# Local attention: dividing the probabilities before they are turned, with the values as the stationary operand

**Profile.** One profiled execution on the slowest core, in us unless ns is written; L12 is line 12 of the kernel. 1 busy time (PEld: TensorE's weight loads), 2 busy tenths in 40 slices (PEclk: granted clock), 3 DMA queues, 4 the chain that ended last, 5 costly groups with the idle time before them and its releaser, 6 DMA issues.

```text
span 291.4 us, 4438 instructions; the slowest of 8 cores (286.8 to 291.4 us)
## 1 busy us (share of the span) xinstructions
PE 254.9 (87%) x1425; PEld 172.0 (59%) x1425; DVE 193.0 (66%) x520; ACT 156.8 (54%) x414; POOL 101.9 (35%) x143
## 2 busy tenths in 40 slices
PE   5996899898897788989889988988898988998895
PEld 2483365796464445765467636863586556664683
DVE  1556992224822489747985599649975798569863
ACT  2341893334422158634983488527863588248841
POOL 3047000000201079205940297008900593039500
PEclk9799997999977999999999999999999999999999
DMA  7999999103700000000000900072004500000000
GB/s 166 190 325 347 281 291 290 45 0 105 261 0 0 0 2 2 1 2 0 0 2 7 358 0 2 0 241 127 0 0 153 213 0 3 0 0 3 0 2 10
DMA packets 3623, 24.98 MB, mean 86 GB/s; under 512 B 656, under 2 KB 1296, under 8 KB 2192
## 3 DMA queue, kind: packets, MB, share of 16 engines
q1 hardware_dynamic: 3456, 24.44, 26.8%
q10 hardware_dynamic: 144, 0.26, 0.3%
HBM read 24.63 MB, written 0.07 MB: 85 GB/s over the span
## 4 chain that ended last, share of the span: by engine, by line
PE 41%; DVE 29%; issue 16%; POOL 6%; ACT 4%; DMA 1%; POOLq 0%; DVEq 0%
DVE diff_own_keys L1748 5%; PE banks L158 5%; PE banks L1474 4%; DVE diff_own_keys L1765 4%; PE banks L1574 3%; PE banks L1508 3%; PE banks L919 3%; DVE diff_own_keys L1756 3%; DVE diff_own_keys L1754 3%; PE banks L929 2%; DVE k_norm L1774 2%; DVE ssq L1732 2%; PE banks L1397 2%; PE banks L1492 2%; PE banks L1438 2%
## 5 line engine op out<-in xcount | busy, mean ns | idle before, releaser
L194 POOL TENSOR_TENSOR ln_rstd<-ln_var_eps,minus_half 128x1 f32<-128x1 f32 x12 | 6.6, 548 | 125.2 <-DVE ln_var_eps L190 125.2
L1651 ACT ACTIVATE prob<-banks,exp_bias,rn 128x128 f32<-128x128 f32 x96 | 36.1, 458 | 3.4 <-DVE exp_bias L1790 3.0
L158 PE MATMUL banks<-band_bf,ident_bf 128*128 128x512 bf16 x132 | 37.7, 414 | 0.0
L1438 PE MATMUL banks<-own_kT,qT 128*128 128x256 f32 x96 | 26.8, 395 | 3.1 <-ACT qT L1632 2.7
L1367 POOL TENSOR_TENSOR rn<-ssq_floor,minus_half 128x4 f32<-128x4 f32 x24 | 29.0, 1209 | 0.5
L1358 POOL TENSOR_TENSOR rn<-ssq_floor,minus_half 128x4 f32<-128x4 f32 x24 | 24.9, 1038 | 2.0
L1474 PE MATMUL banks<-v,probT 128*128 128x65 f32 x192 | 24.5, 271 | 0.8 <-ACT probT L1659 0.8
L1474 PEld LDWEIGHTS banks<-v,probT 128*128 128x128 f32 x192 | 23.8, 192 | 2.3 <-issue 1.9
L1438 PEld LDWEIGHTS banks<-own_kT,qT 128*128 128x128 f32 x96 | 16.3, 189 | 13.7 <-ACT qT L1632 8.2
L1341 POOL TENSOR_SCALAR ssq_floor<-ssq 128x8 f32<-128x8 f32 (+1 forms) x30 | 8.1, 270 | 37.2 <-DVE ssq L1737 34.8
L158 PEld LDWEIGHTS banks<-band_bf,ident_bf 128*128 128x128 bf16 x132 | 14.1, 109 | 11.4 <-issue 4.1
(11 more groups left out here) (253 smaller groups left out, 549.0 us busy)
## 6 DMA issues: line engine op xcount, KB each, us to landing
w_local<-in_w_local SPq DMA_DIRECT2D x4, 2585.5 KB, 22.3
moe_weights_in_out<-in_w_local SPq DMA_DIRECT2D x2, 2585.5 KB, 11.6
moe_weights_in_out<-in_moe_w SPq DMA_DIRECT2D x4, 1024.0 KB, 17.2
layer_vectors<-in_layer_vectors SPq DMA_DIRECT2D x1, 1152.0 KB, 23.8
w_taylor<-in_w_taylor SPq DMA_DIRECT2D x2, 512.0 KB, 8.1
w_cross<-in_w_cross SPq DMA_DIRECT2D x1, 514.0 KB, 24.2
w_diff<-in_w_diff SPq DMA_DIRECT2D x1, 384.0 KB, 7.1
vectors<-in_vectors SPq DMA_DIRECT2D x1, 324.5 KB, 10.8
```

Of the source, the lines that this page charges most:

```text
L158: self.nc.tensor.matmul(self.bank[bank][:, :], self.identb[:, :], self.maskb[:, :], start=True, stop=True)
L1438: last = nc.tensor.matmul(self.scores[k][:, h * S:(h + 2) * S], self.qT[g % 2][:, c, :], self.kz[g % 2][:, c, :, :], start=False, stop=(h ...
L1651: last = nc.scalar.activation(core.prob[g][:, h * S:(h + 1) * S], self.scores[k][:, j * S:(j + 1) * S], ACT.Exp, bias=self.nb[k % 2][:, j: ...
```

**Old kernel.**

| | us |
|---|---|
| median of 3 runs | 293.58 |
| lowest and highest | 293.41, 294.06 |
| span of the slowest core in the profiled execution | 291.4 |
| TensorE busy in it | 254.9 (87%) |
| VectorE busy | 193.0 (66%) |
| ScalarE busy | 156.8 (54%) |
| GpSimd busy | 101.9 (35%) |
| one local layer, from one first projection to the next (227.02 to 258.21) | 31.2 |

**Computes.**

```python
def attn_layer(x, Wqkv, qs, ksc, Wo):
    q, k, v = split(x @ Wqkv)                     # 16 heads of 64
    q, k = l2norm(q) * qs, l2norm(k) * ksc        # then rotated and scaled
    sim = einsum('bhwie,bhwje->bhwij', q, k) * 8.0
    sim = where(mask, -max, sim)                  # a band of 33 keys
    attn = softmax(sim, -1)
    out = einsum('bhwij,bhwje->bhwie', attn, v)
    return out.reshape(b, n, 1024) @ Wo
for i in range(6):
    x = attn_layer(shift_tokens(x), ...) + x
    x = ffn_layer(shift_tokens(x), ...) + x
```

**Modification.** The exponentials also write the sum of each row. VectorE inverts that sum and multiplies the probabilities by it in SBUF, ahead of the turn. The value product takes v (64 columns of a head) as stationary operand and the turned probabilities as moving operand, and writes even heads to partitions 0 to 63 and odd heads to 64 to 127, so that it comes out as yT, which one store for each part takes to SBUF. The column of ones is no longer read in the local layers. y, its turns and their banks go. The order of the calls changes as shown.

```diff
@@ -1242,8 +1242,7 @@
 
     P_BY_DVE, P_BY_ACT = (1, 2), (0, 3, 4)
 
-    TURNS = [(0, 4, 1), (4, 2, 2), (6, 1, 3), (7, 1, 4)]
-    NT = len(TURNS)
+    Y_BY_DVE, Y_BY_ACT = (1, 4), (0, 2, 3)
 
     def __init__(self, core, ln, moe_w, moe_h, diff_kz):
         self.core, self.nc, self.ln = core, core.nc, ln
@@ -1265,21 +1264,21 @@
-        self.rz = [core.sb(f"rz{i}", [P, G]) for i in range(2)]
+        self.z, self.rz = ([core.sb(f"{n}{i}", [P, G]) for i in range(NG)] for n in ("row_sums", "rz"))
...
@@ -1428,7 +1426,7 @@
                 pe.wait_ge(self.exp_ready, p0 + k - 1)
             else:
 
-                pe.wait_ge(self.y_ready, p0 + 1)
+                y_stored(0)
             nc.tensor.matmul(self.scores[k][:, 0:n * S], core.identb[:, :], core.maskb[:, 0:n * S], start=True,
                              stop=False)
             pe.wait_ge(self.q_stored, n0 + g + 1)
@@ -1445,6 +1443,12 @@
             else:
                 pe.wait_ge(self.p_act, len(self.P_BY_ACT) * l + self.P_BY_ACT.index(k) + 1)
 
+        def y_stored(k):
+            if k in self.Y_BY_DVE:
+                pe.wait_ge(self.yT_dve, len(self.Y_BY_DVE) * l + self.Y_BY_DVE.index(k) + 1)
+            else:
+                pe.wait_ge(self.yT_act, len(self.Y_BY_ACT) * l + self.Y_BY_ACT.index(k) + 1)
+
         def turn_p(k):
             first, n = self.PARTS[k]
             if k < 2:
@@ -1452,7 +1456,7 @@
                 pe.wait_ge(self.t_ready, n0 + k + 1)
             else:
                 p_stored(k - 2)
-            pe.wait_ge(self.exp_ready, p0 + k + 1)
+            pe.wait_ge(self.pn_ready, p0 + k + 1)
             for h in range(first, first + n):
                 last = nc.tensor.transpose(self.turned_p(k)[:, (h - first) * S:(h - first + 1) * S],
                                            core.prob[h // G][:, h % G * S:(h % G + 1) * S], ident)
@@ -1464,50 +1468,28 @@
 
                 pe.wait_ge(self.t_ready, n0 + k + 3)
             elif k == 3:
-                pe.wait_ge(self.y_ready, p0 + 2)
+                y_stored(1)
             else:
 
                 pe.wait_ge(self.exp_ready, p0 + (4 if k == 2 else 5))
             pe.wait_ge(self.v_stored, 2 * l + first // 8 + 1)
             p_stored(k)
             for h in range(first, first + n):
-                last = nc.tensor.matmul(self.out[k][:, (h - first) * VWF:(h - first + 1) * VWF],
-                                        core.probT[h // G][:, h % G * S:(h % G + 1) * S], core.v[:, h, :], start=True,
-                                        stop=True)
+                rows, c = slice(h % 2 * HD_F, (h % 2 + 1) * HD_F), (h - first) // 2
+                last = nc.tensor.matmul(self.out[k][rows, c * S:(c + 1) * S], core.v[:, h, 0:HD_F],
+                                        core.probT[h // G][:, h % G * S:(h % G + 1) * S], start=True, stop=True)
             last.then_inc(self.out_ready, 1)
 
-        def turn_y(i):
-            first, n, part = self.TURNS[i]
-
-            if i == 0:
-                pe.wait_ge(self.q_stored, n0 + NG)
-            elif i == 1:
-                pe.wait_ge(self.k_stored, n0 + NG)
-            elif i == 2:
-                pe.wait_ge(self.yT_dve, 2 * l + 1)
-            else:
-                pe.wait_ge(self.yT_act, 2 * l + 1)
-            pe.wait_ge(self.y_ready, p0 + part + 1)
-            for c in range(n):
-                last = nc.tensor.transpose(self.ybank[i % 2][:, c * S:(c + 1) * S],
-                                           core.y[:, (first + c) * P:(first + c + 1) * P], ident)
-            last.then_inc(self.y_turned, 1)
-
-        def output(*chunks):
-            for c in chunks:
-                if c == 0:
-
-                    pe.wait_ge(self.exp_ready, p0 + 3)
-                    pe.wait_ge(self.yT_dve, 2 * l + 1)
-                elif c == self.TURNS[1][0]:
-                    pe.wait_ge(self.yT_act, 2 * l + 1)
-                elif c == self.TURNS[2][0]:
-                    pe.wait_ge(self.yT_act, 2 * l + 2)
-                elif c == self.TURNS[3][0]:
-                    pe.wait_ge(self.yT_dve, 2 * l + 2)
+        def output(k):
+            first, n = self.PARTS[k]
+            if k == 0:
+
+                pe.wait_ge(self.exp_ready, p0 + 3)
+            y_stored(k)
+            for c in range(first // 2, (first + n) // 2):
                 last = nc.tensor.matmul(self.o[:, 0:D], core.yT[:, c * P:(c + 1) * P],
                                         self.wl(l, "o")[:, c * D:(c + 1) * D], start=(c == 0), stop=(c == QC - 1))
-            if chunks[-1] == QC - 1:
+            if k == self.NP - 1:
                 last.then_inc(self.o_ready, 1)
 
         project_first(1)
@@ -1539,19 +1521,15 @@
         values(1)
         turn_p(2)
         turn_p(3)
-        turn_y(0)
+        output(0)
         turn_p(4)
         values(2)
+        output(1)
         values(3)
-        output(0, 1)
         values(4)
-        turn_y(1)
-        turn_y(2)
-        output(2, 3)
-        turn_y(3)
-        output(4, 5)
-        output(6)
-        output(7)
+        output(2)
+        output(3)
+        output(4)
         core.keep_clock(1, ATTN_DUM)
 
     def ffn_tensor(self, pe, l):
@@ -1649,7 +1627,8 @@
             for j in range(n):
                 h = first % G + j
                 last = nc.scalar.activation(core.prob[g][:, h * S:(h + 1) * S], self.scores[k][:, j * S:(j + 1) * S],
-                                            ACT.Exp, bias=self.nb[k % 2][:, j:j + 1], scale=self.rn[g][:, h:h + 1])
+                                            ACT.Exp, bias=self.nb[k % 2][:, j:j + 1], scale=self.rn[g][:, h:h + 1],
+                                            accum_out=self.z[g][:, h:h + 1])
             last.then_inc(self.exp_ready, 1)
 
         def store_p(k):
@@ -1659,11 +1638,10 @@
             nc.scalar.copy(core.probT[first // G][:, at:at + n * S], self.turned_p(k)[:, 0:n * S]).then_inc(
                 self.p_act, 1)
 
-        def store_y(i):
-
-            first, n, _ = self.TURNS[i]
-            act.wait_ge(self.y_turned, t0 + i + 1)
-            nc.scalar.copy(core.yT[:, first * P:(first + n) * P], self.ybank[i % 2][:, 0:n * S]).then_inc(
+        def store_y(k):
+            first, n = self.PARTS[k]
+            act.wait_ge(self.out_ready, p0 + k + 1)
+            nc.scalar.copy(core.yT[:, first * HD_F:(first + n) * HD_F], self.out[k][:, 0:n // 2 * S]).then_inc(
                 self.yT_act, 1)
 
         square_first(1)
@@ -1687,12 +1665,13 @@
         store_k(3)
         store_q(3)
         exponent(2)
+        store_y(0)
         exponent(3)
         exponent(4)
         store_p(3)
+        store_y(2)
         store_p(4)
-        store_y(1)
-        store_y(2)
+        store_y(3)
         core.load_act_table(ACT.Gelu)
 
     def ffn_scalar(self, act, l):
@@ -1792,19 +1771,16 @@
 
         def invert(k):
             first, n = self.PARTS[k]
-            dve.wait_ge(self.out_ready, p0 + k + 1)
-            if k >= 2:
-                dve.wait_ge(self.y_ready, p0 + k - 1)
-            nc.vector.reciprocal(self.rz[k % 2][:, 0:n], heads(self.out[k][:, 0:n * VWF], n)[:, :, HD_F]).then_inc(
-                self.rz_ready, 1)
+            g, hs = first // G, slice(first % G, first % G + n)
+            dve.wait_ge(self.exp_ready, p0 + k + 1)
+            nc.vector.reciprocal(self.rz[g][:, hs], self.z[g][:, hs]).then_inc(self.rz_ready, 1)
 
         def normalise(k):
             first, n = self.PARTS[k]
-            i = k % 2
-            o3 = heads(self.out[k][:, 0:n * VWF], n)
+            g, hs = first // G, slice(first % G, first % G + n)
+            p = heads(core.prob[g][:, :], G)[:, hs, :]
             dve.wait_ge(self.rz_ready, p0 + k + 1)
-            nc.vector.tensor_tensor(heads(core.y[:, first * HD_F:(first + n) * HD_F], n), o3[:, :, 0:HD_F],
-                                    along(self.rz[i][:, 0:n], HD_F), ALU.mult).then_inc(self.y_ready, 1)
+            nc.vector.tensor_tensor(p, p, along(self.rz[g][:, hs], S), ALU.mult).then_inc(self.pn_ready, 1)
 
         def store_p(k):
             first, n = self.PARTS[k]
@@ -1812,10 +1788,10 @@
             nc.vector.tensor_copy(core.probT[first // G][:, 0:n * S], self.turned_p(k)[:, 0:n * S]).then_inc(
                 self.p_dve, 1)
 
-        def store_y(i):
-            first, n, _ = self.TURNS[i]
-            dve.wait_ge(self.y_turned, self.NT * l + i + 1)
-            nc.vector.tensor_copy(core.yT[:, first * P:(first + n) * P], self.ybank[i % 2][:, 0:n * S]).then_inc(
+        def store_y(k):
+            first, n = self.PARTS[k]
+            dve.wait_ge(self.out_ready, p0 + k + 1)
+            nc.vector.tensor_copy(core.yT[:, first * HD_F:(first + n) * HD_F], self.out[k][:, 0:n // 2 * S]).then_inc(
                 self.yT_dve, 1)
 
         if l > 0:
@@ -1843,32 +1819,32 @@
         sum_keys(2)
         maxima(1)
         keys_by_norm(2)
+        invert(0)
+        normalise(0)
         square_sums(3)
         cos_terms(3)
         sin_terms(3)
```

(19 more changed lines are left out.)

**Forecast.** VectorE was taken to set a local layer's pace first, TensorE its last part. Exponentials ending 2.5 us later put the output 3.6 (or 3.1) us later; six layers, 18.6 to 21.6 us, shaded to 18.5, gave 312 us, range 303 to 319.

**Outcome.** Slower: a run takes 11.0% more time than it did.

The changed kernel takes 325.87 us (median of 4 runs, 323.79 to 326.41) against 293.5 us for the kernel before (292.83 to 294.06, 4 runs): a ratio of 1.110, 95% interval 1.106 to 1.114. It is 32 us slower, 5.4 us for each of the six local layers. The forecast was 18.5 us. In some executions the cores of one die show a lower granted clock and take some per cent longer; the ratios and intervals here leave those executions out.

What follows compares the result with a forecast made beforehand.

Steps and rivals of the forecast that it cites:

- Every TensorE term of the sum: Local layer's end: turn, store, values and output take near 3.7 us of TensorE; eight turns of y, 1.2 us, go.
- The order as the main cost: Each division stands between exponential and turn while TensorE works in order; second turn moves from 242.34 to about 244.5.
- The forecast of a layer: Local layer: last exponential ends near 248.9 instead of 246.36, 2.5 us later; output near 255.0 instead of 251.40.
- The 3.6 us a layer of the sum: Output of a local layer ends 3.6 us later, or 3.1 us if values with 64 stationary columns load faster.
- the forecast's shading down to 18.5 us: Six local layers give 18.6 to 21.6 us more, shaded down to 18.5 us.
- were to move by 1.6 us: Scores of parts 3 and 4, standing behind the second turn on TensorE, come 1.6 us later.
- VectorE's work: Division covers 128 columns a head instead of 64; about 1 us more a layer, 0.8 us ahead of third and fourth groups.
- The sums on ScalarE: ScalarE reads a sum for each head, 0.09 us each, 0.36 us for four heads.
- The 1.2 us of the turns of y: Eight turns of y leave the TensorE-bound end of a local layer: chain pieces of 0.63, 0.33 and 0.24 us.
- The way to the other side: Divisions slip into gaps, exponentials end as before, 1.2 us of turns saved a layer: 286 us; faster by over 0.2%: 0.06.

**Why the prediction was wrong.**

The direction was right, and so was much of the mechanism, but the time lay outside the range: 325.9 us against 312 (303 to 319).

- **What failed.** Every TensorE term of the sum was priced by rows of the kernel before, where the clock was 1.00 throughout the layer, and the clock was taken to stay there. By the forecast's own steps TensorE was to wait longer, 0.8 us for the first division and about 2 us ahead of the second turn, but only the length of the waits was counted. In the changed kernel TensorE stood idle 2.06 to 2.30 us ahead of the first turn in all 48 layers (six on each of eight cores). The granted clock fell to 0.50 behind that gap in 32 of them, in 24 it fell in the output part, where the other waits for divisions lie, and in 4 it did not fall. These 4 took 34.9 to 35.0 us, the mean layer 36.5. With unused matmuls in the gaps, and nothing else changed, the clock held, all layers took 34.8 us, and the time fell from 325.87 to 315.58 us. That 10 us is the miss: 315.6 us would have been inside the range.
- The Trainium skill, in "TensorE: Matmul & The Clock Gate", section "Part 1: The HAM clock gate", says that "the default state is throttled, and activity releases the throttle". The trace agrees in most layers: 0.50 granted behind the empty stretch in 32 of 48, 1.00 in all with it filled. The same page calls the cost of the ramp less than 1% of a typical span; here it was 3% (10.3 of 325.9 us), since the gaps come anew in each layer, and the measurement decides.
- **The order as the main cost.** The forecast held that each division now stands between exponential and turn while TensorE works in order. That is so. Of the 3.47 us that a layer became longer at full clock (31.32 to 34.79), the wait alone is 1.95 us: with every division still done, but written to a tile that nobody reads, and the turns waiting for the exponentials only, the layer took 32.84 us. Wait and clock together are 20 of the 32 us (325.87 to 305.58).
- **The forecast of a layer.** It put the last exponential's end at 22.0 us of the layer, 2.5 us later than before, and the output's end at 28.1 us. With the clock held they were at 22.0 us (229.2 less 207.17) and 28.0 us (235.15 less 207.17). The 3.6 us a layer of the sum were 3.47; six of them are 20.8 us, and the forecast's shading down to 18.5 us, for which it gave no reason, only took it further off. Part of this agreement is luck. On the way there the scores of the fourth and fifth part were to move by 1.6 us and moved by 2.6 (18.5 against 15.9 us into the layer, and 19.7 against 17.1), while what ScalarE was to add behind them, its sums and a store, was largely hidden.
- **VectorE's work.** The forecast let it grow by about 1 us a layer, and by about 0.8 us ahead of the third and fourth head groups. The divisions did grow by 1.1 us a layer (11.1 to 17.6 us in all), and with them back on VectorE and nobody waiting the second turn came 0.8 us later (16.2 against 15.4 us into the layer). The new passes, against none, lengthen the layer by 1.30 us; that is another comparison, since the kernel before had a division too. **The sums on ScalarE,** forecast at 0.09 us a head, or 1.4 us for the sixteen of a layer, moved the layer by 0.37 us; the rest was hidden.
- **The 1.2 us of the turns of y.** A kernel without them, with the values stationary and with no division at all, gained 1.34 us a layer (31.32 to 29.98 us, 286.9 us in all), but only with the first store of yT ahead of the second part's exponentials. How much of it the turns alone are is not shown, since that kernel also lacks the division. Where the change put that store, behind those of the third part, it kept a bank from the scores of the fifth, and 1.19 of the 1.34 us went back (293.9 us). The forecast named this store only as 0.37 us of ScalarE's time, not as a wait of TensorE, VectorE and ScalarE for each other.
- **The way to the other side,** divisions that slip into gaps and 286 us: VectorE was busy 1.97 of 2.00 us ahead of the first division, so that one found no gap, and the last exponential ended 2.5 us later instead of as before. That a kernel without any division took 286.9 us is no sign for it.

The main cause of the 32 us: the division moved into the chain exponential, division, turn, on an engine that is full there, and TensorE, which works in order, stood idle 35.0 us in all for it and lost its clock by waiting. With the turns no longer waiting for the division, and all its work still done, the time fell from 325.87 to 305.58 us. Of the rest, about 10 us against the kernel before, VectorE's passes (1.30 us a layer), ScalarE's sums (0.37) and the late store (1.19) cost more than the missing turns and division gave back (1.34).

**What to carry to other kernels.**

Count a new wait on TensorE twice: once for the wait itself, and once for what may run at half clock behind it, even where the kernel before held full clock in the same stage. Whether it falls can differ from one layer to the next, so read more than one. Ask of a normalisation that may stand on either side of a matmul who waits for it there: behind the value product it was 64 columns wide a head, ahead of the turn it was 128, and TensorE's turns and all behind them waited for it. When a result's bank is freed by another engine than before, ask where in that engine's order the freeing now stands: one store, moved by a few calls in the kernel without division, was worth 7 us (293.9 to 286.9).

**What the runs showed of the hardware.**

The value product became faster by its operands alone. All instances of it in the kernel before, and then in the kernel without division (durations in ns are minimum, median, maximum):

```profile
L1474 PEld LDWEIGHTS banks<-v,probT x192: 186/192/193, 113.8 to 280.5; 128*128 128x128 f32 x192
L1474 PE MATMUL banks<-v,probT x192: 220/275/296, 113.8 to 280.5; 128*128 128x65 f32 x192
```

```profile
L1479 PEld LDWEIGHTS banks<-probT,v x192: 132/136/137, 115.2 to 282.2; 128*64 128x64 f32 x192
L1479 PE MATMUL banks<-probT,v x192: 272/273/324, 115.2 to 282.3; 128*64 128x128 f32 x192
```

A weight load of 64 columns took 136 ns and one of 128 took 192 ns, while a matmul record of 128 moving columns took 273 ns and one of 65 took 275 ns. Four heads (eight records) took 0.66 us instead of 1.00 to 1.08 us. The weight loads of eight records took 0.97 to 1.08 us before, as long as the product, and 0.42 to 0.46 us after, so before the product probably went at the pace of its loads. Twice the moving columns did not lengthen a record. That makes about 0.4 us for each group of four heads, of which only those at the layer's end lie on the path; how the 1.34 us divide between this, the missing turns and the missing division was not tried apart.

The same gap did not always cost the clock. Ahead of the first turn of the changed kernel TensorE was idle 2.06 us or more in all 48 layers, and the clock fell behind it in 32. In the kernel without the sums and without the wait, behind a stretch of 0.6 us busy in 2 us, it fell on one core and not on another of the same run. So the price of such a stretch is not one number: in the changed kernel a fall behind the first gap added 0.6 to 0.7 us to a layer of 35.0 us, one in the output part 1.4 to 1.6 us, and both 2.2 to 4.3 us. What decides between the layers stays open.
